# Dividing the copies of the attention values anew: ScalarE five pieces of eight, VectorE three, in another order

## The chip, the cores and the metric

The kernel runs on one core of a Trainium2 chip. The metric is the time on the device of one execution, in microseconds (us); lower is better. Three runs of the kernel before gave 427.10, 428.55 and 428.83 us, a median of 428.55 us.

## The reference, cut to what matters

The program is a small vision tower. 64 images of 7 x 7 patches are embedded to 49 tokens of 256 numbers each; a causal attention of 16 heads of 16 numbers is added, then a feed-forward part in which eight experts choose tokens. The change touches the attention alone:

```python
qkv = x @ w_qkv                                   # x: 49 tokens of an image, normalized
Q, K, V = (qkv[:, :, 0], qkv[:, :, 1], qkv[:, :, 2])
Q = apply_rope(Q); K = apply_rope(K)
attn = jnp.einsum('bqhd,bkhd->bhqk', Q, K) * scale
attn = jax.nn.softmax(causal(attn), axis=-1)
out = jnp.einsum('bhqk,bkhd->bqhd', attn, V).reshape(B, S, dim)
return out @ w_proj + b_proj
```

V is made by matmuls into PSUM, the accumulator memory, and has to be copied to SBUF before `attn @ V` can use it. That copy is what the change divides in another way.

## The kernel before, in words

`build_attention` (from L154) works on pairs of images: 32 pairs in eight groups of four. A loop of 37 steps, `for t in range(LAST)`, is written out once for every engine, and the order of the work in a step is the order of the lines; the engines meet at semaphores only. In step t, TensorE (PE) does the scores of pair t (`score`, L343: a mask at L354, then the products at L360), the transposes of the probabilities of pair t-1 (`transpose_probs`, L380), the projection of pair t-2 (L389, L391), a part of the preparation of the next group, and at its end the product with V of pair t-1 (`attend`, L474). With g = t // 4 + 1 and i = t % 4, the part for the next group is queries and keys in steps with i = 0 or 1 (L405), and values in steps with i = 2 or 3 (`values`, L421), two pairs in each. There are 14 steps with values: t = 2, 3, 6, 7, 10, 11, 14, 15, 18, 19, 22, 23, 26 and 27. Some steps also embed a tile of patches (`embed`, L449; of the 14, steps 6, 10, 11, 14 and 18), and some turn a normalized tile (`first_rows`, L431).

The first pair of values of a step lies in bank 0 of the PSUM tensor p_s and the second in bank 1. The scores of the next step go to the same banks, so `score` waits for all copies of them (`wait_values`, L291, called at L351). In each pair, image b lies on the partitions from 64 b on. Each pair is copied to `v_blocks` in four pieces: half (the even or the odd heads, which go to the partitions from 0 or from 64 on) by image. ScalarE (ACT) copies the four pieces of the first pair (`spread_values`, L583, copy at L589) and VectorE (DVE) the four of the second (L794).

What stands around these copies in the queues, in order:

- VectorE: the row maximum of the scores (L764), the subtractions (L769), the residual sum of pair t-2 (L781) and its statistics (L783), **the value copies (L794)**, the row sums of the probabilities (L799), small operations (L804, L808, L811), the sum of an embedded tile (L682, L686), the low part of a turned tile (`normal_low`, L701), and the attention output times the inverse sums (L829). Then the next step's L764.
- ScalarE: the copies of the transposed probabilities (L633), the exponentials (L642), the high part of new patches (L572), **the value copies (L589)**, the high part of a turned tile (L580), the router's logits (L660), another copy for the router (L663), and the inverse sums (L667).
- GpSimd (POOL): normalizations (L864, L868), L898, one head's block of the keys (`head_blocks`, L845, in steps with values), and the second normalization (L909, L912).

`score` waits also for the embedded tile (L349) and for GpSimd's blocks (L347); `transpose_probs` waits for `normal_low` of the step before (L373), since both use the bank p_pT1.

Of the kernel before, what the change touches and what calls it, by code (L numbers as in the profile page):

```python
# [13 lines left out]
T = 49  # L14
IMGS = 2
PAIRS = 32
TOK = IMGS * T
TP = 64
# [3 lines left out]
GP = 4  # L22
# [13 lines left out]
HEADS, HD = 16, 16  # L36
STRIPS, SH = 4, 4
SC = SH * T
HPAIRS = HEADS // 2
# [32 lines left out]
def wait(eng, sem, value):  # L72

    if isinstance(value, int) and value <= 0:
        return
    eng.wait_ge(sem, value)
# [77 lines left out]
def build_attention(nc, io, h_all, xn2_all, logits, consts):  # L154

    with ExitStack() as ctx:
# [134 lines left out]
        def wait_values(eng, n):  # L291

            late = max(0, n - GP)
            wait(eng, act_v, 4 * (min(n, GP) + (late + 1) // 2))
            wait(eng, dve_v, 4 * (late // 2))

        block = ctx.enter_context(nc.Block())

# [266 lines left out]
        def _(act):  # L565
# [60 lines left out]
            for t in range(LAST):  # L626
                g, i = t // GP + 1, t % GP
                if exists(t - 1, PAIRS):
                    u = t - 1
                    wait(act, pe_av, u)  # L630
                    for half, src in enumerate((p_t0, p_t1)):
                        wait(act, pe_pT, 2 * u + half + 1)
                        nc.scalar.copy(view(probsT, 0, P, half * 4 * TOK, [[TOK, 4], [T, IMGS], [1, T]]),  # L633
                                       view(src, 0, P, 0, [[P, 4], [TP, IMGS], [1, T]])).then_inc(act_pT, 1)
                if t == 0:
                    normal_high(6)
                if exists(t, PAIRS):
                    wait(act, dve_sum, t - 1)
                    wait(act, pe_pT, 2 * (t - 1))
                    for half in range(2):  # L640
                        wait(act, dve_sub, 2 * t + half + 1)
                        nc.scalar.activation(view(probs[t % 2], 0, P, half * HPAIRS * TP, [[TP, HPAIRS], [1, T]]),  # L642
                                             view(scores, 0, P, half * HPAIRS * T, [[T, HPAIRS], [1, T]]),
                                             ACT.Exp, scale=float(HD) ** -0.5).then_inc(act_exp, 1)
                for u in EMBEDDED.get(t, ()):
                    if CAST <= u + 1 < TILES:
                        patches_high(u + 1)
                if exists(g, GROUPS) and i == 1:
                    wait(act, pool_turn, 2 * g + 1)
                    wait(act, pe_s, GP * (g - 1))  # L650
                    for j in range(2):
                        block_of_head(g, j)
                if exists(g, GROUPS) and i >= 2:
                    spread_values(g * GP + (i - 2) * 2, 0)
                for u in TURNED.get(t, ()):
                    normal_high(u)
                if exists(t - 4, PAIRS):
                    wait(act, pe_lg, t - 3)
                    wait(act, pe_x2T, upto(t - 2))
                    nc.scalar.copy(logits[0:TOK, (t - 4) * E:(t - 3) * E], p_t0[0:TOK, 0:E]).then_inc(act_lg, 1)  # L660
                if exists(t - 3, PAIRS):
                    wait(act, pe_x2T, t - 2)
                    nc.scalar.copy(xn2T[:], p_t0[:, E:E + DC * TOK]).then_inc(act_x2T, 1)  # L663
                if exists(t - 1, PAIRS):
                    wait(act, pe_inv, t)
                    wait(act, dve_attn, t - 1)
                    nc.scalar.copy(view(row_wide, 0, P, 0, [[TOK, DC], [T, IMGS], [1, T]]),  # L667
                                   view(p_mix, 0, P, D, [[P, DC], [TP, IMGS], [1, T]])).then_inc(act_inv, 1)

        @block.vector  # L670
        def _(dve):
# [86 lines left out]
            for t in range(LAST):  # L758
                g, i = t // GP + 1, t % GP
                turning = exists(g, GROUPS) and i < 2  # L760
                new = EMBEDDED.get(t, ())
                if exists(t, PAIRS):
                    wait(dve, pe_s, t + 1)
                    nc.vector.tensor_reduce(row_max[:], view(p_s, 0, P, 0, [[512, STRIPS], [T, SH], [1, T]]), AX,  # L764
                                            ALU.max).then_inc(dve_max, 1)
                    wait(dve, dve_max, t + 1)
                    for half in range(2):
                        wait(dve, act_exp, 2 * (t - 1) + half + 1)
                        nc.vector.tensor_tensor(view(scores, 0, P, half * 2 * SC, [[SC, 2], [T, SH], [1, T]]),  # L769
                                                view(p_s, 0, P, half * 1024, [[512, 2], [T, SH], [1, T]]),  # L770
                                                view(row_max, 0, P, half * HPAIRS, [[SH, 2], [1, SH], [0, T]]),
                                                ALU.subtract).then_inc(dve_sub, 1)
                if t == 0:
                    normal_low(6)
                if exists(t - 2, PAIRS):
                    u = t - 2
                    rest = h_all[0:TOK, u * D:(u + 1) * D]
                    for e in range(last_tile(max(u * TOK - 1, 0)) + (u > 0), last_tile(u * TOK + TOK - 1) + 1):
                        wait_rows(dve, e)
                    wait(dve, pe_proj, u + 1)  # L780
                    nc.vector.tensor_tensor(rest, p_mix[0:TOK, 0:D], rest, ALU.add).then_inc(dve_res, 1)  # L781
                    wait(dve, dve_res, t - 1)
                    nc.vector.bn_stats(stats2[0:TOK, :], rest).then_inc(dve_st2, 1)  # L783
                for u in new:
                    if u in BORROWED:
                        embedded(u)
                        first_stats(u)
                if exists(g, GROUPS) and i >= 2:
                    p = g * GP + (i - 2) * 2 + 1
                    wait(dve, pe_v, p + 1)  # L790
                    wait(dve, pe_av, p - 2 * GP + 1)
                    for half in range(2):
                        for b in range(IMGS):
                            nc.vector.tensor_copy(values_place(p, half, b),  # L794
                                                  view(p_s, TP * b, T, 512 + half * HD, [[2 * HD, HPAIRS], [1, HD]])
                                                  ).then_inc(dve_v, 1)
                if exists(t, PAIRS):
                    wait(dve, act_exp, 2 * (t + 1))
                    nc.vector.tensor_reduce(row_sum[:], view(probs[t % 2], 0, P, 0, [[TP, HEADS], [1, T]]), AX,  # L799
                                            ALU.add).then_inc(dve_sum, 1)  # L800
                if exists(t - 2, PAIRS):
                    wait(dve, dve_st2, t - 1)
                    wait(dve, pool_xn2, t - 2)
                    nc.vector.bn_aggr(moments2[0:TOK, :], stats2[0:TOK, :]).then_inc(dve_mom2, 1)  # L804
                if exists(t, PAIRS):
                    wait(dve, dve_sum, t + 1)
                    wait(dve, pool_wide, t)
                    nc.vector.reciprocal(row_inv[:], row_sum[:]).then_inc(dve_rec, 1)  # L808
                if exists(t - 2, PAIRS):
                    wait(dve, dve_mom2, t - 1)  # L810
                    nc.vector.tensor_scalar(var_eps2[0:TOK, :], moments2[0:TOK, 1:2], EPS, None, ALU.add  # L811
                                            ).then_inc(dve_eps2, 1)
                for u in new:
                    if u in BORROWED:
                        first_moments(u)
                if turning:
                    times_cosines(g, i)
                    times_sines()
                for u in new:
                    if u not in BORROWED:  # L820
                        embedded(u)
                        first_stats(u)
                for u in TURNED.get(t, ()):
                    normal_low(u)
                if exists(t - 1, PAIRS):
                    wait(dve, act_inv, t)
                    wait(dve, pe_av, t)
                    wait(dve, pe_proj, t - 1)
                    nc.vector.tensor_tensor(attnT[:], p_av[:, 0:DC * TOK], inverse, ALU.mult).then_inc(dve_attn, 1)  # L829
                for u in new:  # L830
                    if u not in BORROWED:
                        first_moments(u)
# [746 lines left out]
```

## Time and profile before

| what | value |
|---|---|
| median of three runs | 428.55 us |
| the profiled execution's own time | 428.21 us |
| its span, from the first to the last instruction | 426.4 us |
| attention part, within the span | about 41 to 292 us |
| mean TensorE clock granted | 0.98 of full speed, 1.00 from 41.4 to 290 us |
| PE busy from 41.4 to 290 us (248.6 us) | 235.3 us |
| DVE, ACT, POOL busy in the same stretch | 209.1, 123.7 and 186.9 us |

The span is 1.8 us shorter than the execution's own time: what lies ahead of the first instruction and behind the last. "Idle before" in a row is the time in which that engine did nothing ahead of the instruction, with the releaser that ended it; the timeline shows it in brackets from 0.15 us on. PEld are TensorE's weight loads, which are issued by the same queue as its matmuls, so a wait of PE shows at the weight load. "issue" means that the profile names no releaser. TensorE takes its waits one by one, so some idle time stands ahead of a group that has many of them even where nothing is late.

### The profile page before, as it was taken

The page shows a single profiled execution, that of the slowest core. Times are in us where ns is not written, and L with a number is a line of the kernel's source. Part 1 is how long each engine was busy: PE and PEld are TensorE (multiplying, and loading weights), DVE is VectorE, ACT ScalarE, POOL GpSimd, SP SyncE. Part 2 cuts the span into 40 slices and gives each one's busy share as a digit, 9 for nine tenths or more (in the row PEclk, how much of TensorE's full clock was granted, in tenths as well). Part 3 has the DMA queues.
Part 4 walks back from the last instruction along what each step waited for, and adds up shares of the span by engine and source line. Part 5 has one row for each costly group of instructions (what it writes and reads, how often), then busy time and mean ns, then how long its engine had stood idle before and what let it go on. Part 6 is the DMA issues. An engine that isn't in the chain of part 4 may idle for free. (4 is left out here: it accounts for less than half of the span.)

```text
span 426.4 us, 12193 instructions
## 1 busy us (share of the span) xinstructions
PE 391.4 (92%) x4556; PEld 339.1 (80%) x4556; DVE 316.3 (74%) x731; ACT 205.0 (48%) x525; POOL 259.5 (61%) x233
## 2 busy tenths in 40 slices
PE   7878997899999999999999898997999889999896
PEld 4867886788888998798798677776988788997674
DVE  4656868888888888888888887893586586867264
ACT  4527355355455544544544544552113447665553
POOL 7886586888889888888875746635042364541000
PEclk8989999999999999999999999999699999999999
DMA  8831330121022113011000000000300312200044
GB/s 238 293 116 46 101 97 7 40 62 50 20 72 62 50 51 86 18 50 51 15 14 9 4 2 2 3 3 2 100 0 2 100 37 84 66 14 1 2 151 152
DMA packets 11987, 24.20 MB, mean 57 GB/s; under 512 B 1483, under 2 KB 6283, under 8 KB 11931
## 3 DMA queue, kind: packets, MB, share of 16 engines
q1 hardware_dynamic: 11931, 23.43, 17.9%
q8 instruction: 38, 0.62, 0.6%
q14 instruction: 18, 0.15, 0.1%
HBM read 17.00 MB, written 3.21 MB: 47 GB/s over the span
## 5 line engine op out<-in xcount | busy, mean ns | idle before, releaser
L633 ACT COPY probsT<-p_pT 128x392 f32<-128x392 f32 x64 | 28.0, 488 | 72.1 <-PE p_pT L380 72.1
L839 POOL TENSOR_TENSOR patch_lo<-patches,patch_hi 128x768 fp32r<-128x768 f32 x19 | 36.3, 1913 | 14.9 <-ACT patch_hi L572 14.8
L909 POOL TENSOR_TENSOR small<-small 98x1 f32<-98x1 f32 x32 | 18.0, 563 | 41.3 <-DVE small L811 41.3
L912 POOL TENSOR_SCALAR xn_all<-h_all,small 98x256 f32<-98x256 f32 x32 | 39.3, 1227 | 3.3
L764 DVE TENSOR_REDUCE row_max<-p_s 128x16 f32<-128x784 f32 x32 | 31.1, 972 | 12.8 <-PE p_s L360 12.7
L380 PE MATMUL p_pT<-consts,probs 128*128 128x128 f32 x256 | 34.9, 279 | 3.0 <-issue 3.0
L380 PEld LDWEIGHTS p_pT<-consts,probs 128*128 128x128 f32 x256 | 27.4, 141 | 12.5 <-issue 12.4
L642 ACT ACTIVATE probs<-scores 128x392 f32<-128x392 f32 x64 | 30.9, 532 | 9.4 <-DVE scores L769 9.4
L769 DVE TENSOR_TENSOR scores<-p_s,row_max 128x392 f32<-128x392 f32 x64 | 33.2, 561 | 1.1
L868 POOL TENSOR_SCALAR xn<-h_tile,small 128x256 f32<-128x256 f32 x26 | 32.2, 1237 | 2.7
L389 PE MATMUL p_mix<-w_proj,attnT 128*98 128x256 f32 x128 | 33.0, 380 | 0.5 <-DVE attnT L829 0.5
L845 POOL TENSOR_SCALAR k_blocks<-k_turned,consts 128x784 f32<-128x784 f32 x14 | 31.7, 2263 | 0.0
L799 DVE TENSOR_REDUCE row_sum<-probs 128x16 f32<-128x784 f32 x32 | 30.7, 960 | 0.4
L580 ACT CAST xnT_hi<-p_pT 128x196 fp32r<-128x196 f32 (+3 forms) x55 | 11.2, 261 | 39.1 <-PE p_pT L431 38.8
L360 PE MATMUL p_s<-k_blocks,q_turned 32*49 32x196 f32 x1024 | 29.0, 334 | 0.0
L1415 POOL TENSOR_TENSOR qk<-straight,turned 64x768 f32<-64x768 f32 x8 | 14.5, 1812 | 17.4 <-issue 11.2
L1373 DVE TENSOR_TENSOR turned<-p_qke,slot_angles 32x768 f32<-32x768 f32 x16 | 15.2, 948 | 11.4 <-PE p_qke L1203 11.1
L449 PE MATMUL p_s<-w_tok_hi,patch_hi 128*128 128x256 f32 x138 | 21.1, 288 | 1.8 <-ACT w_tok_hi L601 1.8
L389 PEld LDWEIGHTS p_mix<-w_proj,attnT 128*98 128x98 f32 x128 | 19.3, 165 | 4.1 <-DVE attnT L829 0.9
L794 DVE COPY v_blocks<-p_s 49x128 f32<-49x128 f32 x56 | 16.2, 289 | 8.1 <-PE p_s L421 6.8
L710 DVE TENSOR_TENSOR turn_cos<-p_s,consts 128x784 f32<-128x784 f32 x16 | 15.6, 975 | 8.6 <-PE p_s L405 7.3
L449 PEld LDWEIGHTS p_s<-w_tok_hi,patch_hi 128*128 128x128 f32 x138 | 19.2, 193 | 2.7 <-ACT w_tok_hi L601 2.0
(205 smaller groups left out, 1118.1 us busy)
## 6 DMA issues: line engine op xcount, KB each, us to landing
patches<-in_patchesT SPq DMA_DIRECT2D x22, 384.0 KB, 8.8
out_rows<-final SPq DMA_DIRECT2D x8, 392.0 KB
w_e<-in_L_ffn_Wqkv SPq DMA_DIRECT2D x8, 384.0 KB, 3.2
k_blocks<-in_patchesT SPq DMA_DIRECT2D x4, 384.0 KB, 7.4
h_all<-h_tile SPq DMA_DIRECT2D x13, 98.0 KB
wo_e<-in_L_ffn_Wo SPq DMA_DIRECT2D x8, 128.0 KB, 2.5
k_blocks<-in_L_tok_W SPq DMA_DIRECT2D x2, 384.0 KB, 4.6
k_blocks<-in_L_attn_w_qkv SPq DMA_DIRECT2D x1, 768.0 KB, 9.8
```

Source lines behind the costliest of these rows:

```text
L360: last = nc.tensor.matmul(p_s[b * TP:b * TP + T, s * 512:s * 512 + SC], q_turned[g % 2][32 * s:32 * (s + 1), half * GT + img * T:half * GT ...
L380: last = nc.tensor.transpose(dst[:, g * P:(g + 1) * P], probs[t % 2][:, hp * P:(hp + 1) * P], ident)
L389: nc.tensor.matmul(p_mix[0:TOK, 0:D], attnT[:, c * TOK:(c + 1) * TOK], w_proj[:, c * D:(c + 1) * D], start=c == 0, stop=False)
L449: last = nc.tensor.matmul(embed_bank(u), x[:, c * P:(c + 1) * P], w[:, c * D:(c + 1) * D], start=n == 0 and c == 0, stop=n == 2 and c == K ...
L642: nc.scalar.activation(view(probs[t % 2], 0, P, half * HPAIRS * TP, [[TP, HPAIRS], [1, T]]), view(scores, 0, P, half * HPAIRS * T, [[T, HP ...
L764: nc.vector.tensor_reduce(row_max[:], view(p_s, 0, P, 0, [[512, STRIPS], [T, SH], [1, T]]), AX, ALU.max).then_inc(dve_max, 1)
L769: nc.vector.tensor_tensor(view(scores, 0, P, half * 2 * SC, [[SC, 2], [T, SH], [1, T]]), view(p_s, 0, P, half * 1024, [[512, 2], [T, SH], ...
L799: nc.vector.tensor_reduce(row_sum[:], view(probs[t % 2], 0, P, 0, [[TP, HEADS], [1, T]]), AX, ALU.add).then_inc(dve_sum, 1)
L839: nc.gpsimd.tensor_tensor(patch_parts[u % 2][1][:], raw_patches(u), patch_parts[u % 2][0][:].bitcast(F32), ALU.subtract).then_inc(pool_plo, 1)
L845: nc.gpsimd.tensor_scalar(view(k_blocks[g % 2], 0, P, j * T, [[GI * SC, 2], [SC, GI], [1, T]]), view(k_turned, 0, P, 0, [[GT, 2], [T, GI], ...
L868: nc.gpsimd.tensor_scalar(xn[u % 2][:], h_tile[u % 3][:], moments[u % 2][:, 0:1], rstd[u % 2][:, 0:1], ALU.subtract, ALU.mult).then_inc(po ...
L912: nc.gpsimd.tensor_scalar(xn2_all[0:TOK, u * D:(u + 1) * D], h_all[0:TOK, u * D:(u + 1) * D], moments2[0:TOK, 0:1], rstd2[0:TOK, 0:1], ALU ...
```

## The change

In a step with values ScalarE now copies five pieces: the first pair's two pieces of the even heads, then from the second pair the piece of the even heads and image 0, then the first pair's two pieces of the odd heads. VectorE copies the other three pieces of the second pair, the one of image 0 last, and waits ahead of that one for ScalarE's third piece, which reads the same bank and the same partitions. ScalarE waits for the second pair's values before its third piece; its wait for the place in `v_blocks` asks for one more pair. `wait_values` counts five and three in place of four and four.

```diff
--- before.py
+++ after.py
@@ -291,8 +291,8 @@
         def wait_values(eng, n):
 
             late = max(0, n - GP)
-            wait(eng, act_v, 4 * (min(n, GP) + (late + 1) // 2))
-            wait(eng, dve_v, 4 * (late // 2))
+            wait(eng, act_v, 4 * min(n, GP) + 5 * ((late + 1) // 2))
+            wait(eng, dve_v, 3 * (late // 2))
 
         block = ctx.enter_context(nc.Block())
 
@@ -651,7 +651,13 @@
                     for j in range(2):
                         block_of_head(g, j)
                 if exists(g, GROUPS) and i >= 2:
-                    spread_values(g * GP + (i - 2) * 2, 0)
+                    p = g * GP + (i - 2) * 2
+                    wait(act, pe_av, p - 2 * GP + 2)
+                    for k, half, b in ((0, 0, 0), (0, 0, 1), (1, 0, 0), (0, 1, 0), (0, 1, 1)):
+                        wait(act, pe_v, p + k + 1)
+                        nc.scalar.copy(values_place(p + k, half, b),
+                                       view(p_s, TP * b, T, k * 512 + half * HD, [[2 * HD, HPAIRS], [1, HD]])
+                                       ).then_inc(act_v, 1)
                 for u in TURNED.get(t, ()):
                     normal_high(u)
                 if exists(t - 4, PAIRS):
@@ -789,11 +795,12 @@
                     p = g * GP + (i - 2) * 2 + 1
                     wait(dve, pe_v, p + 1)
                     wait(dve, pe_av, p - 2 * GP + 1)
-                    for half in range(2):
-                        for b in range(IMGS):
-                            nc.vector.tensor_copy(values_place(p, half, b),
-                                                  view(p_s, TP * b, T, 512 + half * HD, [[2 * HD, HPAIRS], [1, HD]])
-                                                  ).then_inc(dve_v, 1)
+                    for half, b in ((0, 1), (1, 1), (1, 0)):
+                        if b == 0:
+                            wait(dve, act_v, 4 * GP + 5 * ((p - GP) // 2) + 3)
+                        nc.vector.tensor_copy(values_place(p, half, b),
+                                              view(p_s, TP * b, T, 512 + half * HD, [[2 * HD, HPAIRS], [1, HD]])
+                                              ).then_inc(dve_v, 1)
                 if exists(t, PAIRS):
                     wait(dve, act_exp, 2 * (t + 1))
                     nc.vector.tensor_reduce(row_sum[:], view(probs[t % 2], 0, P, 0, [[TP, HEADS], [1, T]]), AX,
```

## Rows read from the trace of the kernel before

**Rows 1.** The page's table of busy time, share of the span, instructions.

```profile
PE 391.4 (92%) x4556; PEld 339.1 (80%) x4556; DVE 316.3 (74%) x731; ACT 205.0 (48%) x525; POOL 259.5 (61%) x233
```

**Rows 2.** Groups by line and form: busy us, mean ns, idle before.

```profile
L794 DVE COPY v_blocks<-p_s 49x128 f32<-49x128 f32 x56 | 16.2, 289 | 8.1 <-PE p_s L421 6.8
...
L589 ACT COPY v_blocks<-p_s 49x128 f32<-49x128 f32 x56 | 14.5, 259 | 1.1
```

**Rows 3.** Timeline, step 2 into 3: start us, length us, engine, line, what.

```profile
66.22 0.41 PE L421 MATMUL p_s<-w_qkv_hi,xnT_lo 128*128 128x256 f32 x2
...
66.67 1.25 DVE L794 COPY v_blocks<-p_s 49x128 f32<-49x128 f32 x4 [0.51 <-PE p_s L421]
...
67.95 0.97 DVE L799 TENSOR_REDUCE row_sum<-probs 128x16 f32<-128x784 f32 x1
68.03 0.14 PEld L354 LDWEIGHTS p_s<-mask_cols,mask_rows 64*128 64x128 bf16 x4 [0.62 <-issue]
...
69.82 0.86 PEld L380 LDWEIGHTS p_pT<-consts,probs 128*128 128x128 f32 x8 [0.95 <-issue]
```

**Rows 4.** Timeline, a step boundary without values before it (step 11 into 12).

```profile
142.85 0.42 PEld L474 LDWEIGHTS p_av<-probsT,v_blocks 128*32 128x32 f32 x32 [0.17 <-issue]
...
143.39 0.14 PEld L354 LDWEIGHTS p_s<-mask_cols,mask_rows 64*128 64x128 bf16 x4
...
144.53 0.86 PEld L380 LDWEIGHTS p_pT<-consts,probs 128*128 128x128 f32 x8 [0.30 <-issue]
```

**Rows 5.** Timeline, step 7 into step 8.

```profile
106.77 1.25 DVE L794 COPY v_blocks<-p_s 49x128 f32<-49x128 f32 x4 [0.48 <-PE p_s L421]
...
107.81 0.34 ACT L667 COPY row_wide<-p_mix 128x196 f32<-128x196 f32 x1
...
109.37 0.49 DVE L701 TENSOR_TENSOR xnT_lo<-p_pT,xnT_hi 128x196 fp32r<-128x196 f32 x2
...
109.77 0.35 DVE L829 TENSOR_TENSOR attnT<-p_av,row_wide 128x196 f32<-128x196 f32 x1
```

**Rows 6.** Timeline of PEld, where step 8 begins its transposes.

```profile
110.14 0.86 PEld L380 LDWEIGHTS p_pT<-consts,probs 128*128 128x128 f32 x8 [1.16 <-issue]
```

**Rows 7.** Timeline, step 26 into step 27.

```profile
262.87 0.14 PEld L354 LDWEIGHTS p_s<-mask_cols,mask_rows 64*128 64x128 bf16 x4 [0.35 <-issue]
...
264.10 0.36 DVE L829 TENSOR_TENSOR attnT<-p_av,row_wide 128x196 f32<-128x196 f32 x1
...
264.38 0.96 DVE L764 TENSOR_REDUCE row_max<-p_s 128x16 f32<-128x784 f32 x1
...
266.00 0.30 PEld L421 LDWEIGHTS p_s<-w_qkv_hi,xnT_hi 128*128 128x128 f32 x2 [0.24 <-DVE scores L769]
```

**Rows 8.** Timeline, step 6 (which embeds a tile) into step 7.

```profile
98.53 1.11 ACT L589 COPY v_blocks<-p_s 49x128 f32<-49x128 f32 x4
98.62 1.25 DVE L794 COPY v_blocks<-p_s 49x128 f32<-49x128 f32 x4 [0.52 <-PE p_s L421]
...
101.22 0.43 DVE L682 TENSOR_TENSOR h_tile<-p_s,b_tok 128x256 f32<-128x256 f32 x1
...
101.37 0.42 PEld L474 LDWEIGHTS p_av<-probsT,v_blocks 128*32 128x32 f32 x32 [0.17 <-issue]
...
102.08 0.14 PEld L354 LDWEIGHTS p_s<-mask_cols,mask_rows 64*128 64x128 bf16 x4 [0.30 <-issue]
```

**Rows 9.** Timeline, step 3 into step 4, GpSimd's part.

```profile
69.31 0.57 POOL L909 TENSOR_TENSOR small<-small 98x1 f32<-98x1 f32 x1 [3.80 <-DVE small L811]
...
73.39 2.27 POOL L845 TENSOR_SCALAR k_blocks<-k_turned,consts 128x784 f32<-128x784 f32 x1
...
75.84 0.14 PEld L354 LDWEIGHTS p_s<-mask_cols,mask_rows 64*128 64x128 bf16 x4 [1.51 <-issue]
```

**Rows 10.** Timeline, a hand-over from ScalarE to VectorE in step 22.

```profile
227.28 0.34 ACT L667 COPY row_wide<-p_mix 128x196 f32<-128x196 f32 x1
...
227.93 0.36 DVE L829 TENSOR_TENSOR attnT<-p_av,row_wide 128x196 f32<-128x196 f32 x1 [0.41 <-ACT row_wide L667]
```

## The prediction, as it was put on record before the change was run

> **What bounds the kernel now.** I began with the page's table of busy time: PE 92%, DVE 74%, ACT 48% [rows 1]. That says that TensorE is the bound on average and that ScalarE has room, not what a VectorE copy is worth. For that I read the timeline at each of the 32 step boundaries and asked what ends the idle time ahead of TensorE's first weight load (L354) and ahead of its transposes (L380).
>
> First the pauses that are there when nothing is late. After step 11 the weight loads of L474 end at 142.85 + 0.42 = 143.27 and the next step's L354 begins at 143.39: 0.12 us. Ahead of L380 the unforced pause is 0.30 us [rows 4]. What stands above these is a wait.
>
> Then the steps with values, of which there are 14. They fall in three kinds.
>
> *Exposed, seven steps (2, 7, 15, 19, 22, 26, 27).* In step 2, VectorE begins its copies at 66.67, 0.04 us after the values' last matmul (66.22 + 0.41 = 66.63), and goes on without a pause to the row sums at 67.95; TensorE stood 0.62 us ahead of L354, and 0.95 us ahead of L380 [rows 3]. In step 7 the boundary itself is nearly clean, but L380 waits 1.16 us, until the low part of a turned tile (L701, which ends at 109.86) has left the bank [rows 5, 6]; steps 15 and 19 show the same (1.05 and 1.23 us). In step 26 L354 waits 0.35 us for the copies, and because VectorE comes late to the next row maximum (264.38, straight behind L829) TensorE waits again, at L421, for the subtracted scores [rows 7]; step 22 and, as to L354, step 27 are the same. In all seven the reader is to see one thing: from the first value copy to the instruction that TensorE waits for, VectorE has no idle time. What one copy less takes from VectorE, it takes from the path.
>
> *Exposed in part, three steps (6, 14, 18).* An embedding covers the copies themselves, but VectorE then goes without a pause to L682, and L354 waits for it: weight loads end at 101.37 + 0.42 = 101.79, L354 begins at 102.08 with 0.30 us idle [rows 8]. Above the unforced 0.12 this is 0.18 us.
>
> *Covered, four steps (3, 10, 11, 23).* After steps 3 and 23 the score waits for GpSimd's L845, which ends at 73.39 + 2.27 = 75.66, right ahead of L354 at 75.84 [rows 9]. Steps 10 and 11 are packed with TensorE's own work; step 11's boundary is the unforced one [rows 4].
>
> **The change part by part.**
>
> *One copy less on VectorE.* Four copies and the pause behind them take 67.95 − 66.67 = 1.28 us [rows 3], so one is 0.32 us (0.289 of its own [rows 2]). Exposed steps: 7 × 0.32 = 2.24 us. In steps 22 and 26 only 0.35 − 0.12 = 0.23 us comes out at L354, but the rest comes out at L421, where VectorE is again the one waited for. Partly exposed steps: the visible excess caps it, 3 × 0.18 = 0.54 us. Covered steps: 0. Their cover is GpSimd's chain in 3 and 23. That chain starts from L909, which waits for VectorE's L811 of the step before [rows 9], so it moves forward by what step 2 (or 22) gave and passes that on, while step 3's own copy lies beside it. If that cover were gone, each of the four would give up to 0.32 more, 1.28 us in all.
>
> *VectorE's third copy waits for ScalarE's third.* In the exposed steps ScalarE's third piece starts with VectorE's first, since both wait for the second pair's values, and is done 0.26 us later [rows 2]; VectorE's third would begin 0.64 us after its first, so the wait is over in time. In the partly exposed steps ScalarE's queue is later: it starts 0.09 us ahead of VectorE at a pitch of (1.11 − 0.26) / 3 = 0.28 us [rows 8], so its third piece ends 0.28 × 2 + 0.26 − 0.09 = 0.73 us after VectorE's first start. The trace of before has no such hand-over. The nearest rows are 0.04 us, the time from the last matmul to a VectorE copy that reads PSUM [rows 3], and 0.31 us, from a ScalarE copy's end (227.62) to L829 at 227.93, which reads SBUF too [rows 10]. I take 0.04, the same instruction with the same source. The third copy then ends at 0.73 + 0.04 + 0.29 = 1.06 in place of 1.25: 0.19 us early, just enough for the 0.18. With 0.31 it would end 0.08 us later than now, and 0.54 us of the sum would turn into a loss of 0.24.
>
> *One copy more on ScalarE, and its waits.* ScalarE's last piece ends 0.28 × 2 + 0.26 = 0.82 us after VectorE's first start, VectorE's last at 0.32 × 2 + 0.29 = 0.93. ScalarE isn't the last one, with 0.1 us to spare, and TensorE asks for it before it asks for VectorE. What is queued behind it (L580, L660, L663, L667) slips by about 0.4 us in the steps where ScalarE ran ahead. The nearest user is L829: in step 7, L667 ends at 108.15 and would end at about 108.6, against L829 at 109.77, or 109.3 after the gain [rows 5]. So 0.7 us cover it; if that were gone, the slip would come through at up to 0.4 us a step. The stricter wait for the place in `v_blocks` asks for a product with V that is two or three steps old by the loop's indices: nothing. No DMA is issued by, and nothing on SP or GpSimd is moved past, what changes.
>
> *Two engines read bank 1 at once.* Now they read different banks at the same time, at 259 and 289 ns a copy [rows 2]; after the change ScalarE's third piece (image 0) overlaps VectorE's first (image 1). Nothing in this trace shows that. The bounds are 0 and one whole copy, 0.26 us, if they took turns; I take 0, since the mean durations show no trace of one engine's reading in the other's, in the banks they use now. The Trainium skill, "PSUM — Partial Sum Buffer", section "PSUM bank collisions raise a hardware error", says that two engines must not be in one bank and 32-partition quadrant at once, but that different quadrants of one bank may; images 0 and 1 are in different quadrants. Its simpler wording, to guard by bank, would have the two take turns; no row here decides, and by it the sum would lose 0.26 us in each exposed step.
>
> **The sum.** 2.24 + 0.54 = 2.78 us. The profiled execution took 428.21 us by its own time (426.4 of span and 1.8 around it), so 425.4 us; the median of the runs lies 0.34 us above that execution, which gives 425.8 us.
>
> **Rivals.** *A, ScalarE's longer queue takes over part of the path.* L580, whose result L701 and the transposes need, stands right behind the copies. If the slip came through in steps 7, 15 and 19 and the hand-over ate the gain of 6, 14 and 18, then 0.96 + 0.54 = 1.50 us are lost: gain 1.28, 427.3 us. For it: ScalarE has no idle time between copies and L667 in step 7. Against it: 0.7 us of slack at L829.
>
> *B, reads of one bank take turns.* VectorE's first copy takes 0.26 us more, and 0.06 of the 0.32 is left in each exposed step: gain about 0.4 us (the part in steps 6, 14 and 18 goes too), 428.1 us. For it: no row shows such reads. Against it: nothing but the order that puts the two on different partitions.
>
> *C, slower: the hand-over to VectorE's third copy is dear.* It decides in every step with values. In an exposed step ScalarE's third ends at 0.26, so the new last copy is later than the old (1.25) once the hand-over takes over 1.25 − 0.29 − 0.26 = 0.70 us. At 1.0 us each exposed step would lose 0.30 (2.1 in all) and each partly exposed one 0.73 + 1.0 + 0.29 − 1.25 = 0.77 (less some cover, say 2 in all): about 4 us slower, 432.5 us. For it: a VectorE queue that stands still for another engine, with the row sums behind it. Against it: the dearest hand-over that I found is 0.31 us [rows 10].
>
> *D, nothing changes*, because another semaphore stands right behind the copies everywhere: 428.5 us. Against it: TensorE's idle time in three places is ended by VectorE by name [rows 7].
>
> **How the numbers follow.** Forecast 0.62, its own range 424.9 to 426.4; A 0.17; B 0.12; C 0.05; D 0.04. A measurement of this kernel can tell about 0.5%, 2.1 us, from no change. The forecast lies 2.8 us down, so a miss of a quarter of the sum already puts it within 0.5%; I give faster 0.60, same 0.35 and slower 0.05. The range runs from 424.8 (the sum plus half of what the covered steps could give, and 0.3 for the scatter of the median) to 427.8 (beyond A and part of B); C, D and some of B are left out.
>
> **What would show it.** In the changed profile: 70 copies at L657 or near on ScalarE and 42 on VectorE from p_s; the row sums about 0.96 us after VectorE's first copy in place of 1.28; the 0.35 us ahead of L354 after steps 22, 26 and 27 down to no bracket; the waits ahead of L380 after steps 7, 15 and 19 about as long as before but 0.3 us earlier in their step; steps 6, 14 and 18 shorter by 0.2 us; durations of both copies unchanged (B: VectorE's first near 0.55 us). It is wrong if TensorE's idle time in those places is ended by ScalarE (A), if VectorE stands ahead of its third copy in steps without embedding (C), or if the attention part is less than 2 us shorter.

## The result and the profile after

Six runs of each kernel: the kernel before 428.60 us in the median (427.10 to 429.95), the changed kernel 424.65 us (424.40 to 424.79). The ratio is 0.991, 95% interval 0.9889 to 0.9931. The profiled execution took 424.73 us, with a span of 422.9 us. So the change makes the kernel faster by about 0.9%; the gain is larger than the forecast, and the time lies 0.15 us below the range.

To see where the time went, the span is cut in three: ahead of step 2's first mask matmul (L354), from there to the last product with V (L474), and behind it. All steps with values lie in the middle part, which is called *the stretch* below; its ends are two start times in the timeline. The part behind goes up to the end of VectorE's last sum; some 3.4 us of the span, the storing of the result, come after it and are left out.

| kernel | ahead | stretch | against before | behind |
|---|---|---|---|---|
| before | 60.15 | 231.70 | | 131.07 |
| after | 59.99 | 228.58 | -3.12 | 130.86 |

The prediction's sum for the stretch was -2.78. Cut by the start of L354 in each step, the gain comes from these places. Where a step's gain comes out at two boundaries they are added: 7, 15 and 19 with the step behind each, 22 with 23, and 26 and 27 with 28.

| steps | predicted | measured |
|---|---|---|
| 2 | 0.32 | 0.32 |
| 6, 14, 18 | 0.18 each | 0.19, 0.20, 0.18 |
| 7, 15, 19 | 0.32 each | 0.46, 0.32, 0.47 |
| 22 | 0.32 | 0.32 |
| 26 and 27 | 0.64 | 0.69 |
| 3, 10, 11, 23 | 0 | 0.01 or less (the 0.11 at the boundary of 23 stands in the row of 22) |
| 17, without values | 0 | -0.10 |
| all others | 0 | 0.07 together |

The profile after. The page's table of busy time answers to [rows 1]:

```profile
PE 391.4 (93%) x4556; PEld 339.2 (80%) x4556; DVE 311.3 (74%) x717; ACT 208.9 (49%) x539; POOL 258.9 (61%) x233
```

14 copies have gone from VectorE to ScalarE. The groups by line and form answer to [rows 2] (busy us, mean ns, idle before); L658 is now ScalarE's copy and L801 VectorE's:

```profile
L658 ACT COPY v_blocks<-p_s 49x128 f32<-49x128 f32 x70 | 18.1, 259 | 2.6 <-PE p_s L421 0.3
...
L801 DVE COPY v_blocks<-p_s 49x128 f32<-49x128 f32 x42 | 12.2, 290 | 8.2 <-PE p_s L421 6.7 <-ACT v_blocks L658 0.5
```

The durations are what they were: 259 ns and 290 ns. Timeline, step 2 into step 3, beside [rows 3]:

```profile
66.50 0.93 DVE L801 COPY v_blocks<-p_s 49x128 f32<-49x128 f32 x3 [0.52 <-PE p_s L421]
...
67.46 0.97 DVE L806 TENSOR_REDUCE row_sum<-probs 128x16 f32<-128x784 f32 x1
67.55 0.14 PEld L354 LDWEIGHTS p_s<-mask_cols,mask_rows 64*128 64x128 bf16 x4 [0.30 <-issue]
...
68.64 0.10 DVE L818 TENSOR_SCALAR small<-small 98x1 f32<-98x1 f32 x1
68.65 0.48 DVE L707 TENSOR_TENSOR xnT_lo<-p_pT,xnT_hi 128x196 fp32r<-128x196 f32 x2
```

The row sums begin 0.96 us after the first copy, in place of 1.28, and L354 waits 0.30 us in place of 0.62. The last two rows show what was not predicted: L707 (L701 before) begins at 68.65, ahead of the end of L818 at 68.74. In the kernel before there is a pause instead. Its timeline has, in step 7 into 8, this row ahead of L701 of [rows 5]:

```profile
109.23 0.10 DVE L811 TENSOR_SCALAR small<-small 98x1 f32<-98x1 f32 x1
```

L811 ends at 109.33 and L701 begins at 109.37, 0.04 us later. Timeline of the changed kernel in the same step:

```profile
106.05 0.93 DVE L801 COPY v_blocks<-p_s 49x128 f32<-49x128 f32 x3 [0.47 <-PE p_s L421]
...
107.01 0.97 DVE L806 TENSOR_REDUCE row_sum<-probs 128x16 f32<-128x784 f32 x1
...
107.48 0.36 ACT L673 COPY row_wide<-p_mix 128x196 f32<-128x196 f32 x1
107.50 0.14 PEld L354 LDWEIGHTS p_s<-mask_cols,mask_rows 64*128 64x128 bf16 x4 [0.21 <-issue]
...
108.19 0.09 DVE L818 TENSOR_SCALAR small<-small 98x1 f32<-98x1 f32 x1
108.20 0.48 DVE L707 TENSOR_TENSOR xnT_lo<-p_pT,xnT_hi 128x196 fp32r<-128x196 f32 x2
108.60 0.35 DVE L836 TENSOR_TENSOR attnT<-p_av,row_wide 128x196 f32<-128x196 f32 x1
...
108.97 0.31 PEld L380 LDWEIGHTS p_pT<-consts,probs 128*128 128x128 f32 x3 [0.63 <-issue]
```

L707 begins 0.08 us ahead of the end of L818 (108.28). The start of L829/L836, counted from VectorE's first copy, went from 109.77 - 106.77 = 3.00 us [rows 5] to 108.60 - 106.05 = 2.55 us: 0.45 us, of which 0.32 is the copy. L380's wait fell from 1.16 [rows 6] to 0.63 us. The boundary of step 26, beside [rows 7]:

```profile
260.10 0.14 PEld L354 LDWEIGHTS p_s<-mask_cols,mask_rows 64*128 64x128 bf16 x4
...
261.13 0.36 DVE L836 TENSOR_TENSOR attnT<-p_av,row_wide 128x196 f32<-128x196 f32 x1
...
261.42 0.97 DVE L770 TENSOR_REDUCE row_max<-p_s 128x16 f32<-128x784 f32 x1
...
263.05 0.30 PEld L421 LDWEIGHTS p_s<-w_qkv_hi,xnT_hi 128*128 128x128 f32 x2
```

Neither L354 nor L421 shows a wait any more; after step 27, 0.18 us of its 0.35 us ahead of L354 stay. And the boundary of step 6, beside [rows 8]:

```profile
98.00 1.40 ACT L658 COPY v_blocks<-p_s 49x128 f32<-49x128 f32 x5
98.10 1.05 DVE L801 COPY v_blocks<-p_s 49x128 f32<-49x128 f32 x3 [0.53 <-PE p_s L421]
...
101.36 0.14 PEld L354 LDWEIGHTS p_s<-mask_cols,mask_rows 64*128 64x128 bf16 x4
```

Here VectorE's three copies take 1.05 us in place of 0.93, since the third waits for ScalarE's third; L354's wait is gone all the same.

### The profile page after: what moved, and what is told of

The parts are those of the page before. It is cut to its first block and busy times, and to the rows that moved or that the text cites. A ratio compares the mean times of both kernels' runs of the same rounds, so it can differ in the third digit from the quotient of the medians.

```text
span 422.9 us, 12193 instructions
## 1 busy us (share of the span) xinstructions
PE 391.4 (93%) x4556; PEld 339.2 (80%) x4556; DVE 311.3 (74%) x717; ACT 208.9 (49%) x539; POOL 258.9 (61%) x233
## 5 line engine op out<-in xcount | busy, mean ns | idle before, releaser
L380 PE MATMUL p_pT<-consts,probs 128*128 128x128 f32 x256 | 34.9, 279 | 1.6 <-issue 1.6
L380 PEld LDWEIGHTS p_pT<-consts,probs 128*128 128x128 f32 x256 | 27.4, 141 | 11.0 <-issue 11.0
L360 PEld LDWEIGHTS p_s<-k_blocks,q_turned 32*49 32x49 f32 x1024 | 17.2, 118 | 5.2 <-issue 5.1
```

Source lines behind the costliest of these rows:

```text
L360: last = nc.tensor.matmul(p_s[b * TP:b * TP + T, s * 512:s * 512 + SC], q_turned[g % 2][32 * s:32 * (s + 1), half * GT + img * T:half * GT ...
L380: last = nc.tensor.transpose(dst[:, g * P:(g + 1) * P], probs[t % 2][:, hp * P:(hp + 1) * P], ident)
```

## The experiments

The diffs are put short: they show the orders of the copies before and behind, and the steps that they hold for. A triple of ScalarE is pair, half, image, and a couple of VectorE half, image (of the second pair). Where an order differs, the counts that the semaphores are compared with follow it. All lines are against the changed kernel. The times of single executions depend on what TensorE's clock does in the parts ahead of and behind the stretch (see the last section), so the stretch is what is compared.

**The change once more, timed** (no edit).

> The changed kernel again, on another chip or day. In the two profiled executions so far the stretch from the mask of step 2 to the last product with V took 231.70 us before and 228.58 after (3.12 less), the part ahead of it took 0.17 less and the part behind it 0.21 less; the medians of six runs differ by 3.95. Theory (the gain is VectorE's time taken off the path, and the rest of the 3.95 is scatter between executions): the stretch again 3.1 us shorter within 0.1, the parts ahead and behind different from before in either direction by up to 0.3, the median ratio between 0.990 and 0.993. Rival (the change also speeds up what lies outside the attention, by the order of the whole program): ahead and behind again 0.2 each shorter and the ratio at or below 0.991.

424.96 us in the median of 12 runs against 428.51 of 17, which is 0.992; the ratio worked out from all the runs is 0.9906, 95% interval 0.9872 to 0.9941. The stretch is 228.55 us, -3.15: in the two profiled executions of the changed kernel it repeats within 0.03 us. The part behind it is 131.06 us, not shorter than before, so the rival of that expectation is out; the part ahead is 59.75 us, 0.41 shorter, a little more than the 0.3 allowed.

**The change in the seven exposed steps only**, in the others four pieces each as before.

```diff
+    return FIVE if t in (2, 7, 15, 19, 22, 26, 27) else FOUR
```

> Five and three pieces in the seven exposed steps alone (2, 7, 15, 19, 22, 26, 27), four and four in the other seven. Theory: the stretch from the mask of step 2 to the last product with V is shorter by 7 x 0.32 = 2.24 us plus what the changed kernel gave beyond my sum (0.35, in steps 7, 19 and 27), so about 2.55 us, and each step outside the seven keeps its length. Rival (the excess comes from the partly exposed and covered steps too): under 2.2 us.

**The same in steps 6, 14 and 18 only, and in steps 3, 10, 11 and 23 only.**

```diff
+    return FIVE if t in (6, 14, 18) else FOUR
```

```diff
+    return FIVE if t in (3, 10, 11, 23) else FOUR
```

> Five and three in steps 6, 14 and 18 alone. Theory: 3 x 0.18 to 0.20 = 0.54 to 0.60 us off the same stretch, all of it in these three steps, and VectorE's third copy begins about 0.15 us late because of its wait. Rival (the hand-over eats it): 0 to 0.25 us.

> Five and three in steps 3, 10, 11 and 23 alone. Theory: 0 within 0.1 us, since GpSimd's block of the keys ends the wait after 3 and 23 and TensorE's own work fills 10 and 11. Rival (these steps give part of the 0.35 us that my sum missed): 0.3 us or more.

Stretch: -2.46, -0.61 and -0.07 us (executions of 422.42, 431.04 and 428.11 us). They add up to -3.14, the whole change. The three kinds of step are as predicted; the exposed ones give 0.22 more than 7 x 0.32 = 2.24, the partly exposed 0.07 more than 0.54. One part of the first expectation did not hold: steps 17 and 18, which have no edit there, became 0.15 and 0.14 us longer, by longer pauses ahead of L354. Without these the exposed steps would have given more than the 2.55 expected.

**ScalarE's fifth copy taken away**: the second pair's piece of the even heads and image 0 is left out of the computation, in all 14 steps, and VectorE waits for nothing.

```diff
-for k, half, b in ((0, 0, 0), (0, 0, 1), (1, 0, 0), (0, 1, 0), (0, 1, 1)):
+for k, half, b in ((0, 0, 0), (0, 0, 1), (0, 1, 0), (0, 1, 1)):
-    wait(dve, act_v, 4 * GP + 5 * ((p - GP) // 2) + 3)
```

> Left out: the piece of the even heads and image 0 of the second pair, in all 14 steps; ScalarE copies its old four, VectorE three, with no wait between them and no bank shared. Theory (all that counts is VectorE's copy less): the stretch from the mask of step 2 to the last product with V as in the changed kernel, 3.1 us shorter than before within 0.1; and the pause behind the small operation of the second normalization is gone as in the changed kernel (the next instruction 0.08 us ahead of its end, not 0.04 behind it). Rival A (ScalarE's fifth copy or the hand-over takes part of the gain): over 0.3 us shorter still than the changed kernel. Rival B (reads of one bank take turns): likewise, and copies shorter than in the changed kernel.

-3.18 (423.80 us): 0.06 from the whole change. So the fifth copy, its sharing of a bank and the wait cost 0.06 us together at most; the same kernel's two executions differ by half of that.

**VectorE's fourth copy put back** behind the three, with ScalarE's third going to a place that nobody reads.

```diff
-for half, b in ((0, 1), (1, 1), (1, 0)):
+for half, b in ((0, 1), (1, 1), (1, 0), (0, 0)):
```

> ScalarE's five copies as in the changed kernel, its third into an unused place, and VectorE all four again, its third behind the wait. What is computed stays the same, one copy is made twice. Theory: the stretch as before within 0.1 us in the exposed steps; in steps 6, 14 and 18 the hand-over makes VectorE about 0.13 us late, so up to 0.4 us longer in all. On the pause behind the small operation: if the number of VectorE's copies sets it, it is +0.04 us as before; if the wait of the third copy sets it, it is -0.08 and steps 7, 15 and 19 get about 0.12 us each.

-1.45 (425.22 us). The theory that only the number of VectorE's copies counts fell here: VectorE does four copies again, and ScalarE five, yet the stretch is 1.45 us shorter than before. Timeline of this kernel, step 7 into 8, VectorE:

```profile
106.28 1.25 DVE L801 COPY v_blocks<-p_s 49x128 f32<-49x128 f32 x4 [0.47 <-PE p_s L421]
107.46 0.95 DVE L806 TENSOR_REDUCE row_sum<-probs 128x16 f32<-128x784 f32 x1
...
108.61 0.09 DVE L818 TENSOR_SCALAR small<-small 98x1 f32<-98x1 f32 x1
108.63 0.48 DVE L707 TENSOR_TENSOR xnT_lo<-p_pT,xnT_hi 128x196 fp32r<-128x196 f32 x2
```

The copies take 1.25 us as in [rows 5], but the row sums begin at 107.46, ahead of their end (107.53), where before they began 0.03 us behind it, and L707 begins 0.07 us ahead of the end of L818. Both pauses have turned into overlaps. In VectorE's queue two things differ from before: the order, which now ends on the piece that reads and writes from partition 0 on, and a wait ahead of the third copy, which in step 7 costs no time. The wait doesn't make the overlaps: the changed kernel has it, and its row sums begin 0.03 us behind the copies all the same; the run without it had the overlap at the first reader of PSUM. Hence a new theory: what the last copy reads and writes decides the two pauses behind it, not how many copies there are.

**ScalarE's second-pair piece last** in its queue, and VectorE waits for it.

```diff
-((0, 0, 0), (0, 0, 1), (1, 0, 0), (0, 1, 0), (0, 1, 1))
+((0, 0, 0), (0, 0, 1), (0, 1, 0), (0, 1, 1), (1, 0, 0))
```

> The changed kernel with ScalarE's piece of the second pair last, not third, so VectorE's last copy waits for ScalarE's fifth. Theory: in the exposed steps ScalarE's fifth ends about 0.68 us after VectorE's first start, against 0.64 for the natural start of the third: some 0.05 us lost in each; in steps 6, 14 and 18 ScalarE's fifth ends 1.3 us after VectorE's first start, VectorE ends at 1.6 in place of 1.06, and the 0.19 gained turns into up to 0.38 lost. The stretch 0.7 to 1.2 us shorter than before. Rival (the order doesn't matter): 3.1 us shorter.

-0.58 (425.41 us). The answer for VectorE's copies in this kernel (they stand at L818) counts its idle time by releaser, with the number of times:

```profile
  PE p_s L437: 6.7, 14
  ACT v_blocks L674: 4.8, 12
```

In 12 of 14 steps VectorE stood 0.40 us in the mean for ScalarE's piece (about 0.73 in steps 6, 10, 11, 14 and 18, about 0.16 in the seven others that are counted); in the changed kernel it is 0.5 us altogether, in 3 (the shortest pauses are not counted). The place of that piece in ScalarE's order is worth 2.5 us. The gain is below the 0.7 to 1.2 expected: steps 10 and 11 became 0.24 us longer each, and I had left them out, since they were covered with the pieces in their old place.

**Six pieces on ScalarE, two on VectorE.**

```diff
+((0, 0, 0), (0, 0, 1), (1, 0, 0), (1, 1, 0), (0, 1, 0), (0, 1, 1))
+((0, 1), (1, 1))
```

> Six pieces on ScalarE and two on VectorE in all 14 steps; VectorE's two are of image 1, so no wait is left. Theory: in steps 7, 15 and 19, where the low part of a turned tile is waited for, another 0.32 us each; in 2, 22, 26 and 27 ScalarE's sixth copy ends 1.11 us after VectorE's first start, so the score waits for ScalarE and 0.1 us or a little more is lost against the changed kernel; steps 6, 14 and 18 are capped as they are. The stretch about 3.5 us shorter than before. Rival (ScalarE's queue becomes the path everywhere): less than 3.1 us shorter.

-4.11 (423.13 us), more than expected: after steps 3 and 23 GpSimd's chain, which starts at VectorE's small operation, passed on 0.3 us more than I had allowed. VectorE's last piece is again one that reads from partition 64 on, and the pause is back. Timeline, step 2 into 3:

```profile
69.02 0.10 DVE L835 TENSOR_SCALAR small<-small 98x1 f32<-98x1 f32 x1
69.15 0.49 DVE L723 TENSOR_TENSOR xnT_lo<-p_pT,xnT_hi 128x196 fp32r<-128x196 f32 x2
```

69.12 to 69.15: held, with two copies only.

The next three test the new theory, and the fourth uses it. **Four and four as before, only VectorE's order changed.**

```diff
-((0, 0), (0, 1), (1, 0), (1, 1))
+((0, 1), (1, 1), (1, 0), (0, 0))
```

> Four and four pieces as before, and ScalarE's as before; only the order of VectorE's four is changed, so that the last one is the piece of the even heads and image 0, which reads and writes from partition 0 on (before: both from 64 on). No copy is saved and no wait added. 
+0.02 (429.87 us), which looks like nothing, but 1.62 us of it come at once between steps 4 and 5, where nothing was changed. Busy time by stretch (the last three numbers are the granted clock, the DMA share and GB/s), and TensorE's timeline in step 4:

```profile
75.00:80.00 5.00, 3.59 (x78) 2.55 (x77) 3.56 (x13) 1.06 (x6) 4.74 (x5) 0.79 0.01 3
...
85.00:90.00 5.00, 4.95 (x100) 4.22 (x99) 3.84 (x10) 1.13 (x6) 4.53 (x6) 1.00 0.38 108
```

```profile
79.07 1.57 PEld L399 LDWEIGHTS p_pT<-consts,probs 128*128 128x128 f32 x8 [0.58 <-issue]
```

The granted clock is 0.79 in the mean of those 5 us and 0.87 in the 5 us behind them (1.00 is the level of 2.4 GHz, and part of them ran at that of 1.2), and the eight weight loads of the transposes take 1.57 us in place of 0.86 [rows 3]. In the kernel before the same 5 us ran at 1.00. An estimate from these means: (0.21 + 0.13) x 5 = 1.7 us of full speed are missing, which is about the jump. With the 1.62 us taken out, which is a correction and no measurement, the order alone gives -1.60 us, with no copy less on VectorE; the run with the copy put back showed -1.45 without any correction.

**The two together: five and three, VectorE ending on a piece that reads and writes from partition 0.**

```diff
+((0, 0, 0), (0, 0, 1), (1, 1, 0), (0, 1, 0), (0, 1, 1))
+((0, 1), (1, 1), (0, 0))
```

> The changed kernel with one swap in the second pair: ScalarE takes the odd heads of image 0 and VectorE the even heads of image 0, as its last. Same number of copies and waits as in the changed kernel, but VectorE's last copy writes from partition 0 on. Theory of the quarters: the row sums begin 0.11 us earlier, which comes out in the seven exposed steps where TensorE isn't yet at its unforced pause: the stretch 3.5 to 3.9 us shorter than before. Rival: 3.1 as in the changed kernel.

-2.37 (423.11 us), with a jump of +1.57 us in the same place:

```profile
75.00:80.00 5.00, 4.10 (x47) 3.15 (x48) 2.90 (x9) 0.79 (x2) 4.40 (x6) 0.66 0.01 3
```

The clock was 0.66, by the same estimate again 1.7 us; with the jump taken out -3.94 us.

**Six and two with that ending.**

```diff
+((0, 0, 0), (0, 0, 1), (1, 0, 1), (1, 1, 1), (0, 1, 0), (0, 1, 1))
+((1, 0), (0, 0))
```

> Six and two as in the run before, but VectorE's two are those of image 0, the last one of the even heads. Theory of the quarters: the 0.04 us pause ahead of the first reader of PSUM behind the copies, which that run had again, turns into the overlap of 0.08, and the row sums begin 0.11 us earlier; in steps 7, 15 and 19 together up to 0.24 us each, at steps 3 and 23 0.11: the stretch 4.6 to 5.0 us shorter than before, against 4.11 in that run. Rival (the pause came with six and two): 4.1 us.

-4.92 (420.51 us), without any correction, and 0.81 more than the other division of six and two.

**Five and three, with one of VectorE's pieces taken from the first pair**, in the half microsecond in which VectorE waited for the second pair's values.

```diff
+((0, 0, 0), (0, 1, 0), (0, 0, 1), (1, 0, 1), (1, 1, 1))
+if (k, half, b) == (0, 0, 1):
+    wait(act, dve_v, 3 * ((p - GP) // 2) + 1)
+for k, half, b in ((0, 1, 1), (1, 1, 0), (1, 0, 0)):
+    wait(dve, pe_v, p + k + 1)
```

> Five and three, but VectorE takes one of its three from the first pair, in the 0.46 us in which it stands idle ahead of the second pair's values; behind those it has two copies, the last one of the even heads and image 0. ScalarE has three of the first pair and two of the second. Theory: VectorE's queue behind the second pair's values is 0.32 us shorter than in the changed kernel, and 0.11 by the quarters, and ScalarE is last nowhere. Steps 7, 15 and 19 then reach TensorE's unforced pause ahead of the transposes (0.33 us each), GpSimd's chain passes on 0.43 us at steps 3 and 23, and steps 26 to 28 give up to 0.4: the stretch about 5.2 us shorter than before, the ratio of the medians 0.988 within 0.003. Rival (TensorE is the bound nearly everywhere after the change): under 4.2 us.

-5.26. Median of six runs 421.17 us (418.20 to 421.93) against 427.37 of 11 for the kernel before beside it; ratio 0.9858, 95% interval 0.9815 to 0.9901. It is faster than the kernel before. Against the changed kernel the two intervals of the ratio overlap a little; the stretch tells them apart, by 2.14 us. Timeline, step 7 into 8:

```profile
106.64 1.03 DVE L801 COPY v_blocks<-p_s 49x128 f32<-49x128 f32 x3
107.60 0.95 DVE L806 TENSOR_REDUCE row_sum<-probs 128x16 f32<-128x784 f32 x1
...
109.67 0.86 PEld L380 LDWEIGHTS p_pT<-consts,probs 128*128 128x128 f32 x8 [0.30 <-issue]
```

The copies begin without idle time ahead of them, and L380 waits 0.30 us, the pause that stands there with nothing late [rows 4].

## Why the prediction was right or wrong

**Right: the direction, and the three kinds of step.** The three experiments by kind show it: exposed, partly exposed and covered steps gave 2.46, 0.61 and 0.07 us where 2.24, 0.54 and 0 were predicted.

**The step that failed is "One copy less on VectorE".** Its term for the exposed steps, 7 x 0.32 = 2.24 us, measured 2.58 (the rows of 2, 7, 15, 19, 22, 26 and 27 in the table). It priced VectorE's part by the number of copies, 0.32 us each, and left out what their order does to the instruction behind them. Before, the last piece was image 1, read from partition 64 on; after, it is image 0, read from partition 0 on. The next VectorE instruction that reads PSUM (L701, L682 or L829) reads from partition 0 on. Before, it began 0.04 us after the end of L811 in the steps with values; after, 0.07 to 0.08 us ahead of it: 0.11 to 0.12 us. This is so in all 14 steps of both kernels. The two explanations that compete with it are out. It isn't the number of copies: four of them with the new ending have the overlap, two with the old ending have the pause. It isn't the wait for ScalarE: without the wait the overlap is there. The order alone, without any division, gives 1.60 us once the jump with the clock is taken out (there the row sums gain as well: they begin 0.07 us ahead of the last copy's end when it writes from partition 0 on, and 0.03 us behind it when it writes from partition 64 on). The Trainium skill, "VectorE: DVE Perf Modes", section "Two Vector instructions with no wait between them", gives this as a model: an instruction starts only after all earlier ones have finished if its input starts in another group of 32 partitions than the last read of that memory, or its output in another than the last output. At the row sums and at the first reader of PSUM behind the copies, in all 14 steps, every kernel here agrees with it; the pieces here start at partition 0 or 64 alone, so that the border lies at 32 is not shown. It gives no duration, and the runs give 0.11 to 0.12 us a time.

The 0.12 us reach the sum only where the instructions behind L811 are the ones waited for. Behind steps 7, 15 and 19 L380 comes 0.46, 0.43 and 0.46 us earlier, where 0.32 was predicted; in the second case the next pause ahead of L354, between steps 16 and 17, is 0.21 in place of 0.11 us and takes 0.1 of it back. Steps 26 and 27 give 0.05 more, which no run separates; I put it down to the same overlap. In steps 2 and 22 it comes to nothing, since GpSimd's chain [rows 9] starts at L811 itself. In the table that is 0.14 + 0.15 + 0.05 = 0.34 us, the whole miss (3.12 - 2.78 = 0.34); what is left in the table, 0.03 more in steps 6, 14 and 18, 0.10 less at step 17 and 0.07 elsewhere, cancels.

**The range** failed by 0.15 us, and it took both: the term and what lies outside the stretch. The forecast of 425.77 misses 424.65 by 1.12 us: 0.34 in the stretch; 0.36 outside it (the profiled executions differ by 3.48 us, the stretches by 3.12); and 0.42 in the medians, since I took the kernel before's 0.34 us between profiled execution and median for the changed kernel too, whose median lies 0.08 below its own. Without the 0.34 the time would have been 424.99 us, and without the other 0.78 it would have been 425.43; either lies in the range. I had allowed 0.3 us for the scatter, and the lower end had room for the covered steps but none for a larger gain in the exposed ones.

**VectorE's third copy waits for ScalarE's third: right.** In the exposed steps no pause; in steps 6, 14 and 18 (and 10 and 11) VectorE stood 0.15 to 0.18 us, the expected 0.13 and the 0.03 that is between any two of its copies. In step 6 ScalarE's third piece ends 0.73 us after VectorE's first start and VectorE's third copy ends at 1.05, where the prediction had 0.73 and 1.06. The hand-over took 0.03 us, near the 0.04 that I chose and far from the 0.31.

**One copy more on ScalarE: right at nothing.** In step 7 L673 ends at 107.84, and L836, which uses it, begins at 108.60. Rival A would have left 1.28 us.

**Two engines in bank 1: right at nothing.** VectorE's copies take 290 ns with ScalarE in the same bank and 290 ns without, and leaving the fifth copy out changes the stretch by 0.06 us. Rival B is out. **Rival C** is out by the 0.03 us, but the experiment with ScalarE's piece last shows its mechanism at work: 12 waits of 0.40 us. **Rival D** is out, since both intervals of the ratio leave out 1.

**Wrong in "What would show it":** the waits ahead of L380 after steps 7, 15 and 19 are not as long as before, but 0.53 and 0.35 us shorter in steps 7 and 15. L354 isn't late there, so it doesn't move with VectorE, and L380's wait takes all of the gain. The size of the term didn't depend on it. And of the 0.35 us after step 27, 0.18 are left, where I expected no bracket.

**What stays open:** why the pause ahead of L354 is at times 0.12 and at times 0.21 us with nothing late (+0.1 or -0.1 at single boundaries in every kernel), and what makes the clock fall in step 4 in two executions of the 14 profiled. Both are kernels in which VectorE ends on the even heads of image 0, but three others that end so don't have it; that the order has a part in it is neither shown nor excluded.

## What to carry to other kernels

When copies are moved between engines, cost the order as well as the count: on VectorE, let the last instruction ahead of the critical one read and write from the partition where the next one reads and writes. Here another order alone gave 1.60 us (1.45 without a correction for the clock, with a wait and a fifth copy on ScalarE beside it), where the whole change gave 3.12, and the best version came from filling VectorE's idle half microsecond ahead of the copies. Compare versions by a stretch of the trace that holds the change, when whole executions scatter by more than the gain.

## What was not expected of the hardware

Executions of the same kernel differed by up to 7.5 us (the kernel before took 423.76 to 431.24 us), and in the profiled ones most of it lies outside the stretch: what is left of each execution without its stretch takes 193.2 to 200.0 us, with the same work. The part behind the stretch is 130.86 us in the changed kernel and 128.13 in the one with the change in exposed steps only. Busy time from 290 us on, of the one and of the other:

```profile
290.00:422.90 132.90, 120.65 (x817) 105.19 (x815) 81.66 (x156) 59.63 (x130) 37.49 (x23) 0.97 0.18 57
```

```profile
290.00:420.60 130.60, 118.22 (x819) 102.65 (x818) 81.66 (x156) 59.70 (x130) 38.03 (x23) 1.00 0.18 58
```

The granted clock is 0.97 in the one and 1.00 in the other, with the same work. All 14 profiled executions fall in three classes here: 130.9 to 131.1 us at 0.97 (seven), 129.6 to 129.8 at 0.99 (three) and 128.1 to 128.2 at 1.00 (four). A single execution can't tell 1 us in its whole time; the stretch, where the clock is 1.00 in the mean, repeated within 0.03 us in the one kernel that was profiled twice.
